# Item moments and scales of the last group moved in VectorE's order; last adds written out; final wait moved to SyncE

**Profile.** The page is one execution under the profiler, slowest core; times in us unless marked ns, Lnnn a source line. Parts: engine busy times, 40 slices in busy tenths (PEclk is TensorE's granted clock), DMA queues, the critical chain, the costliest instruction groups (busy, mean ns, idle before and its releaser), DMA issues.

```text
span 588.4 us, 15554 instructions
## 1 busy us (share of the span) xinstructions
PE 535.2 (91%) x4386; PEld 450.1 (76%) x4387; DVE 380.0 (65%) x1233; ACT 277.2 (47%) x628; POOL 244.2 (42%) x208
## 2 busy tenths in 40 slices
PE   5987887879886999999999999999999999999991
PEld 4755654665655988888888888888888888887781
DVE  2475989888889868558865464554645546464541
ACT  3547766766663663444243342534425334254430
POOL 2000458888776625647233242322423223233222
PEclk9778789786967999899999999999999999999997
DMA  9466355775354343435655234342333424324411
GB/s 243 149 204 180 104 157 171 252 236 183 145 191 112 80 64 46 103 65 112 135 92 72 38 46 62 39 69 36 49 59 40 68 36 50 49 35 52 45 27 19
DMA packets 78094, 57.58 MB, mean 98 GB/s; under 512 B 51346, under 2 KB 71699, under 8 KB 77907
## 3 DMA queue, kind: packets, MB, share of 16 engines
q1 hardware_dynamic: 63698, 38.37, 25.6%
q0 software_dynamic: 13296, 17.83, 18.0%
q10 hardware_dynamic: 1058, 0.85, 0.7%
HBM read 23.18 MB, written 24.55 MB: 81 GB/s over the span
## 4 chain that ended last, share of the span: by engine, by line
PE 65%; POOL 12%; DVE 8%; issue 7%; DMA 4%; ACT 2%; SPq 1%; POOLq 0%; DVEq 0%; ACTq 0%
PE banks L835 28%; PE banks L851 27%; POOL queues L573 5%; POOL rsT L581 3%; DMA out<-nb,token 3%; PE banks L658 2%; POOL rs L564 2%; PE banks L718 2%; DVE stats L1172 2%; PE banks L719 1%; DVE w_low L1255 1%; POOL out L604 1%; PE banks L698 1%; DMA uw<-up_b 1%; PE banks L693 1%
## 5 line engine op out<-in xcount | busy, mean ns | idle before, releaser
L604 POOL DMA_INDIRECT out<-nb,token x71 | 115.6, 1628 | 224.1 <-ACT nb L1046 199.9
L835 PE MATMUL banks<-rT,w_high 128*128 128x256 f16 (+1 forms) x1248 | 198.5, 266 | 6.2 <-DMA rT<-queues 5.7
L851 PE MATMUL banks<-w_high,stage 128*128 x1136 | 188.2, 273 | 1.0 <-issue 0.5
L835 PE MATMUL banks<-rT,w_low 128*128 128x256 f16 (+1 forms) x624 | 164.2, 265 | 0.0
L851 PE MATMUL banks<-w_low,stage 128*128 x568 | 154.8, 273 | 0.0
L1030 ACT ACTIVATE xb<-banks,feat 128x256 f32<-128x256 f32 (+1 forms) x312 | 120.1, 453 | 52.3 <-PE banks L835 45.3
L835 PEld LDWEIGHTS banks<-rT,w_high 128*128 x1248 | 115.0, 99 | 25.5 <-issue 7.6
L851 PEld LDWEIGHTS banks<-w_high,stage 128*128 128x128 f16 x1136 | 110.5, 98 | 14.9 <-issue 2.3
L1046 ACT ACTIVATE nb<-act,gate 128x256 f32<-128x256 f32 x71 | 32.6, 501 | 178.7 <-DVE act L1513 174.6
L1488 DVE TENSOR_TENSOR stage<-xb,stage 128x512 f16<-128x512 f32 (+1 forms) x156 | 100.7, 646 | 5.4
L1486 DVE CAST stage<-xb 128x512 f16<-128x512 f32 (+1 forms) x156 | 67.0, 430 | 56.1 <-ACT xb L1030 54.8
(11 more groups left out here) (186 smaller groups left out, 521.9 us busy)
## 6 DMA issues: line engine op xcount, KB each, us to landing
stage<-expert_w SPq DMA_DIRECT2D x32, 512.0 KB, 4.4
xb<-x SPq DMA_DIRECT2D x8, 512.0 KB, 6.1
out<-rb SPq DMA_DIRECT2D x8, 512.0 KB, 3.2
queues<-pad_row SPq DMA_DIRECT2D x9, 260.0 KB
out<-nb,token POOLq DMA_INDIRECT x71, 4.0
queues<-h_rows,slot POOLq DMA_INDIRECT x64
b<-exp_b SPq DMA_DIRECT2D x1, 1024.0 KB, 6.7
rT<-queues SPq DMA_TRANSPOSE x39
```

What stands on the lines that cost most here:

```text
L604: nc.gpsimd.indirect_dma_start(out=out, out_offset=bass.IndirectOffsetOnAxis(ap=token[:, i.par, s:s + 1], axis=0), in_=yg[:, i.par, s, :], ...
L835: last = nc.tensor.matmul(ps_in(i, c), w[:, at], features(i)[:, v, k, :], start=(n == 0), stop=(n == 3 * DC - 1))
L851: last = nc.tensor.matmul(ps_out(i.par)[:, s, :], v[:, i.par, c, s * P:(s + 1) * P], w[:, at], start=(n == 0), stop=(n == 3 * FC - 1))
```

**Old kernel.**

| what | value |
|---|---|
| median of 3 runs | 590.06 us (589.53 to 590.67) |
| the profiled execution, its time and its span | 590.25 us, 588.4 us |
| TensorE busy, whole span | 535.2 us (91%) |
| VectorE, ScalarE, GpSimd busy | 380.0, 277.2, 244.2 us |
| TensorE busy, 400 to 500 us | 100.00 us, granted clock 1.00 |
| TensorE busy, 212 to 216 us | 4.00 us, granted clock 1.00 |
| TensorE busy, 232 to 236 us | 2.54 us |
| TensorE busy, 240 to 244 us | 4.00 us, granted clock 0.64 |
| start of the last indirect add on GpSimd | 578.73 us, 1.54 us long |

**Computes.**

```python
mu = x.mean(-1, keepdims=True)
var = x.var(-1, keepdims=True)
h = (x - mu) * jax.lax.rsqrt(var + 1e-05) * ln_g + ln_b
m_t = h.mean(1, keepdims=True)
v_t = h.var(1, keepdims=True)
h_norm = (h - m_t) * jax.lax.rsqrt(v_t + 1e-08)
...
h = h_norm * gamma[:, None, :] + beta[:, None, :]
h_flat = h.reshape(-1, D)                       # 4096 x 256
probs = jax.nn.softmax(h_flat @ router_w, axis=-1)
gates, idx = jax.lax.top_k(probs, TOPK)         # 2 of 8
...
hid = jax.nn.relu(jnp.einsum('nd,edf->nef', h_flat, exp_w1) + exp_b1)   # FF = 1024
eout = jnp.einsum('nef,efd->ned', hid, exp_w2) + exp_b2
y = jnp.einsum('ned,ne->nd', eout, combine)
return x + y.reshape(x.shape)
```

**Modification.** On VectorE, item_moments of the last group goes ahead of routes of the group before (it stood behind). The scales of the last group are taken apart: chunk 0 goes ahead of the splits of tile 4, chunk 1 and VectorE's half of the norm behind those splits, and the places of the group before come last. On GpSimd, the adds of the seven half tiles are written out instead of a loop of three with one behind it, and the waits at its end are dropped; SyncE waits for all adds instead.

```diff
@@ sync
                 load(half_tile(TILES // 2, 0))
+                sp.wait_ge(added, (WHOLE * SUB + HALF) * 16)
@@ gpsimd
-                with pool.Fori(WHOLE // 2, TILES // 2) as h:
-                    add_rows(half_tile(h, 0))
-                    add_rows(half_tile(h, 1))
-                add_rows(half_tile(TILES // 2, 0))
-                for par in range(2):
-                    pool.wait_ge(scattered[par], GROUPS // 2 * GT * 2 * 16)
-                pool.wait_ge(filled, (EXPERTS + 1) * 16)
-                pool.wait_ge(added, (WHOLE * SUB + HALF) * 16)
+                for g in range(WHOLE, TILES):
+                    add_rows(half_tile(g // 2, g % 2))
@@ vector
+                def item_scales(i, c):
+                    for k in range(3):
+                        item_scale(i, c, k)
+
                 def item_norms(i):
                     for c in range(DC):
-                        for k in range(3):
-                            item_scale(i, c, k)
+                        item_scales(i, c)
                     item_norm_rest(i, False)
                     item_norm_rest(i, True)
@@
                 splits(tile(3))
+                item_moments(last_group)
                 routes(group_before)
-                item_moments(last_group)
                 add_bias(tile(2))
                 gates(tile(3))
+                item_scales(last_group, 0)
                 splits(tile(4))
+                item_scales(last_group, 1)
+                item_norm_rest(last_group, False)
+                item_norm_rest(last_group, True)
                 places(group_before)
-                item_norms(last_group)
                 add_bias(tile(3))
```

**After the run.** Change in run time: -1.1%.

The kernel after takes 583.48 us in the median (582.23 to 583.74), against 589.90 us before (589.53 to 590.67): a ratio of 0.9894, 95% interval 0.9873 to 0.9915, or 6.3 us faster (5.0 to 7.5). The profiled execution after had a span of 580.3 us, 8.1 us less than the one before.

What follows compares the result with a forecast made beforehand. TensorE was taken to bound the kernel from 200 us on. Wait and low clock, 2.0 + 1.7 = 3.7 us, less 0.9 at rank gave 2.8, plus 0.3 at the end: likeliest 587.0 us, range 585.8 to 589.2.

Steps and rivals of the forecast that it cites:

- The end: After the last add: SyncE's wait lets GpSimd finish under the last add's landing, given 0.3 us of gain.
- The wait of route: Last group's route on TensorE: its 2.0 us wait for ScalarE's item norm goes, the norm ending near 234.2.
- The low clock behind it: Tile 5's layer_in, soon after route's wait: 6.92 us against tile 6's 5.25 at a lower clock, 1.7 us regained.
- The new wait at rank: Rank of the other group: the moments ahead of the routing delay the subtraction, costing about 0.9 us; clock expected to stay up.
- The adds written out: GpSimd's adds at the end: writing them out saves nothing on the chain, the last being outside the loop already.
- The opposite case: Rank's 0.9 us wait lowers the clock too, second dip stays: 0.9 + 1.7 for 2.0 gained, 590.7 us; slower had 0.05.

**Why the prediction was too small.**

The direction and both places of the change were read rightly. The sizes were not, and that of the end above all.

- **Main cause.** The change has two main gains. VectorE's new order takes away a 2.0 us wait of TensorE for the last group's item norm, with the low clock behind it; alone it made the kernel 3.4 us faster (ratio 0.9943, 0.9919 to 0.9967). The wait for the last adds on SyncE lets GpSimd start its 5.4 us drain without the landing of the last add; alone, with the adds still in a loop, it made the kernel 1.9 us faster (0.9968, 0.9950 to 0.9985), with 2.5 us in the trace.
- **The end: forecast 0.3 us, was 2.5.** This is the step that failed. The prediction let GpSimd "finish under the last add's landing" and gave that 0.3 us, from no row, without looking at what GpSimd has to finish. Before, the span ended 5.9 us after the landing (about 582.5 to 588.4), and no busy engine filled them; that gap should have been asked about. The sequencer's rows name it: a drain of 5379 ns on GpSimd that begins when its last wait is over. In all eight traces it ended 5.4 us after the later of two things, the end of the last add's own instruction and the end of the last wait, so a wait for the landing ahead of it is paid in full. Held by SyncE, the landing (3.8 us from the add's start) is over before the drain is. What the drain does in 5.4 us, no run shows.
- **The wait of route goes: right.** It was 2.0 us in all four traces with the old order, and no kernel with the new order has it. In the kernel after, the norm was ready 1.3 us before TensorE came. The forecast had 0.2 us to spare, and did not count that the new wait at rank also holds TensorE back here: with the moments put back, and so without that wait, 0.3 us were left.
- **The low clock behind it: forecast 1.7 us, was 1.7 or 3.3.** The prediction took one trace's 6.92 us against 5.25 for the size. All four executions with the 2.0 us wait had the low clock behind it, two with 1.7 us of loss and two with 3.3, where the route matmuls ran at the low level too. None of the four with the new order had it there. From tile 3's splits to the last group's rank the traces thus put the order's gain at 2.5 to 4.2 us, where 2.8 was forecast.
- **The new wait at rank: forecast 0.9 us, was 0.8, and 0.5 us more** until the next layer_in began (0.33) and in it (5.41 against 5.25). With the moments put back behind the routing, the stretch from tile 3's splits to the last group's rank was 1.24 us shorter (27.94 against 29.18 us), so the price was right in kind and somewhat low. The clock stayed up behind it, as forecast, in all three traces that had this wait.
- **The adds written out: forecast nothing, was 0.4 us in the traces, which is weak, and more in the times.** Alone they gave a ratio of 0.9974 (0.9952 to 0.9997), 0.2 to 2.8 us. The prediction's reason, that the last add was outside the loop already, left out the six adds inside it. What in the loop costs time was not tried.
- **The opposite case,** a second low clock behind the new wait with the first one staying, did not occur.

With 2.5 us for the 0.3 of the end, the prediction's sum would have given 584.8 us, 1.3 us above the measured 583.5. The written-out adds and the larger cases of the low clock are enough for that, but how it divides between them is not shown. The parts add up two ways. By the traces, 2.5 to 4.2 us from the order, 2.5 from the end and 0.4 from the written-out adds make 5.4 to 7.1 us. By the times of the single parts, 3.4, 1.9 and 1.5 us make 6.8. Measured were 6.3 (5.0 to 7.5). The first two profiled executions lie 8.1 us apart because another 2.7 us come from ahead of the changed instructions. Of these, 1.5 us belong to the one trace of the kernel before, between 131 and 151 us, where its granted clock was 0.66 and that of the seven others 0.84 to 0.92; whether any of the other 1.2 us belongs to the change is open.

**What to carry to other kernels.**

Look at what each engine does after its last instruction: here the idle stretch between the last landing and the end of the span was a drain in GpSimd's sequencer, and the wait ahead of it was better held by SyncE, whose own end was short. When a wait of TensorE is priced, price the clock behind it from several executions, since the same wait cost 1.7 or 3.3 us more. When a chain is moved ahead as a whole, ask of each part whether it was late: here the scales were, the moments weren't, and moving them cost 1.2 us. When one profile of each kernel is compared, split it by landmarks and set aside what lies ahead of the first changed instruction: here that was 2.7 of 8.1 us.

**What the runs showed of the hardware.**

GpSimd's drain at the end of its program took 5379 ns in the three traces in which the adds had landed before it, and 7156 or 7157 ns in the five in which it stood right behind the last add, ending 5.4 us after that add's own end. The drains of the others took 13 to 922 ns (SyncE 13 or 120 to 122, VectorE 436 to 439, ScalarE 537 to 539, TensorE 812 to 922). The Trainium skill, "VectorE: DVE Perf Modes", section "The DRAIN you can't avoid", tells of boilerplate drains of about 12 ns on all five engines, from the code around the kernel. The rows here belong to a line of the kernel (L433), so they need not be the same drains; only SyncE's 13 ns comes near that figure.

The low clock did not always need a long wait: three of the eight traces had it behind the route of the other group (granted clock 0.66 to 0.69 from 210 to 215 us; 6.92 and 6.94 us for tile 3's layer_in in two of them, against 5.27 in the kernel after), where TensorE had waited 0.2 to 0.3 us; the other five had a 0.2 us wait there and a granted clock of 1.00. The 0.8 us wait at rank was followed by none in three traces. So the length of one wait did not tell, in these traces, whether the low clock would follow.
